# A graph-attention kernel: the projection matrices loaded in another order, bias sums moved to VectorE, and A made from f16 halves

### Which function is being tuned?

```python
# x: 3327 x 512, adj: 3327 x 3327 of 0 and 1, W_q, W_k, W_v: 512 x 512, all f32
q = x @ W_q.T + b_q
k = x @ W_k.T + b_k
v = x @ W_v.T + b_v
z = (1 / sqrt(512)) * (q @ k.T)
spare_z = z * adj
spare_z = where(spare_z == 0, -10000, spare_z)
out = relu(softmax(spare_z, axis=1) @ v)
result = layernorm(x + out)            # eps 1e-5, no scale or shift
```

### What does the change do?

W_v is loaded right after the first chunk of x, ahead of W_q and W_k; the two bias vectors are loaded through ScalarE's queue; W_k comes in four pieces. x has four slots in place of two, the two new ones in memory that the transposed probabilities use later. VectorE forms the row sums of W_q weighted by b_k, and of W_k weighted by b_q, over the four groups of 128 rows, and TensorE adds over the partitions with a matrix of ones (for c) or a column of ones (for g_bias). W_q and W_k are split into f16 halves in chunks 4 to 11 of the V stage, and A is made as three f16 matmuls for each pair of groups in place of one f32 matmul. The dot of x with c runs two chunks behind where it ran. The loop of the V stage is written out.

```diff
-        pT = [sbuf(f"pT{b}", [P, 2, chunks[b], P], f16) for b in range(BLOCKS)]
+        pT_all = sbuf("pT", [P, 2 * P * sum(chunks)], f16)
+        pT = [pT_all[:, b * 2 * BLK:b * 2 * BLK + 2 * P * chunks[b]].rearrange("p (h c r) -> p h c r", h=2, r=P)
+              for b in range(BLOCKS)]
...
-        bk_rows = stage[0][:, :, :].rearrange("p h n -> p (h n)").bitcast(f32).rearrange("p (k n) -> p k n", k=KD)
+        wk_halves = pT_all[:, 0:2 * KD * D].rearrange("p (k h n) -> p k h n", k=KD, h=2)
+        wq_high = probs[0][:, KD * D:KD * D + KD * D // 2].bitcast(f16).rearrange("p (k n) -> p k n", k=KD)
+        wq_low = adj_t[1][:, KD * D:KD * D + KD * D // 2].bitcast(f16).rearrange("p (k n) -> p k n", k=KD)
+        x_slot = [x_in[0], x_in[1]] + [pT_all[:, 2 * KD * D + 2 * D * i:2 * KD * D + 2 * D * (i + 1)].bitcast(f32)
+                                       for i in range(2)]
+        SLOTS = len(x_slot)
+        c_part, g_part = (stage[i][:, :, :].rearrange("p h n -> p (h n)").bitcast(f32) for i in range(2))
+        ones = g_full[:, 0, :]
...
+        WK_STEP, WQ_STEP, G_PART_STEP = 4, 8, 12
...
+                load_x(c, c % SLOTS, [(x_transposed, c + 1 - SLOTS), (r_dot, c + 1 - SLOTS)])
+
+
+            load_chunk(0)
+            for m in range(KD):
+                sp.dma_start(wv_in[:, m, :], w_v[m * P:(m + 1) * P, :]).then_inc(wv_loaded[m], 16)
+            load_chunk(1)
             for m in range(KD):
                 sp.dma_start(wq_in[:, m, :], w_q[m * P:(m + 1) * P, :]).then_inc(wq_loaded[m], 16)
+            load_chunk(2)
+            load_chunk(3)
             for m in range(KD):
-                sp.dma_start(wv_in[:, m, :], w_v[m * P:(m + 1) * P, :]).then_inc(wv_loaded[m], 16)
+                sp.dma_start(wk_in[:, m, :], w_k[m * P:(m + 1) * P, :]).then_inc(wk_loaded[m], 16)
             sp.dma_start(bv_rows[:, :], b_v.rearrange("(a n) -> a n", a=1).broadcast_to([P, D])
                          ).then_inc(bv_loaded, 16)
-            load_chunk(2, 0)
-            load_chunk(3, 1)
-            sp.dma_start(wk_in, w_k.rearrange("(k p) n -> p k n", p=P)).then_inc(wk_loaded, 16)
-            with sp.Fori(2, PAIRS - 1) as p:
-                load_chunk(2 * p, 0)
-                load_chunk(2 * p + 1, 1)
-            load_chunk(TILES - 2, 0)
-            load_chunk(TILES - 1, 1)
+            for c in range(SLOTS, TILES):
+                load_chunk(c)
...
+            columns = "(k p) -> p k"
+            act.dma_start(bk_cols[:, :], b_k.rearrange(columns, p=P), allow_slow_non_contiguous=True
+                          ).then_inc(biases_loaded, 16)
+            act.dma_start(bq_cols[:, :], b_q.rearrange(columns, p=P), allow_slow_non_contiguous=True
+                          ).then_inc(biases_loaded, 16)
+            take_transposed_x(0)
             for k in range(KD):
                 act.wait_ge(wv_transposed, k + 1)
                 copy(WvT[:, k, 0, :], w_bank[k][:, :], WV_SCALE).then_inc(wvT_high, 1)
-            prepare_pair(0)
-            with act.Fori(1, PAIRS - 1) as p:
-                prepare_pair(p)
+            for c in range(TILES - 2):
+                take_transposed_x(c + 1)
+                if c == 1:
+                    take_c()
+                if c > 0:
+                    finish_r(c - 1)
+                take_v(c)
+                if c in range(WK_STEP, WK_STEP + KD):
+                    k = c - WK_STEP
+                    act.wait_ge(wk_loaded[k], 16)
+                    copy(wk_halves[:, k, 0, :], wk_in[:, k, :], WQK_SCALE).then_inc(wk_high_ready, 1)
+                if c in range(WQ_STEP, WQ_STEP + KD):
+                    k = c - WQ_STEP
+                    act.wait_ge(wq_loaded[k], 16)
+                    copy(wq_high[:, k, :], wq_in[:, k, :], WQK_SCALE).then_inc(wq_high_ready, 1)
...
-                copy(A[:, k, 0, :], w_bank[k][:, :], A_SCALE).then_inc(a_high, 1)
+                copy(A[:, k, 0, :], w_bank[k][:, :], A_SCALE / WQK_SCALE ** 2).then_inc(a_high, 1)
...
-            take_transposed_x(TILES - 1, 1)
-            finish_r(TILES - 1, 1)
-            take_v(TILES - 2, 0)
+            take_transposed_x(TILES - 1)
+            for c in range(TILES - 3, TILES):
+                finish_r(c)
+            take_v(TILES - 2)
             take_g(0, 0)
             take_g(0, 1)
-            take_v(TILES - 1, 1)
+            take_v(TILES - 1)
...
-            nc.vector.memset(bk_rows[:, :, :], 1.0).then_inc(bk_rows_ready, 1)
+            nc.vector.memset(ones, 1.0).then_inc(ones_ready, 1)
 
             nc.vector.memset(stage_last[:, :, width[-1]:], 0.0)
-            dve.wait_ge(bk_rows_ready, 1)
-            dve.wait_ge(biases_loaded, 32)
-            for k in range(KD):
-                nc.vector.tensor_scalar(bk_rows[:, k, :], bk_rows[:, k, :], bk_cols[:, k:k + 1], None, ALU.mult
-                                        ).then_inc(bk_rows_ready, 1)
...
+            def add_weights(part, ready, w, loaded, columns, k):
+
+                dve.wait_ge(loaded[k], 16)
+                if k == 0:
+                    nc.vector.tensor_scalar(part, w[:, k, :], columns[:, k:k + 1], None, ALU.mult).then_inc(ready, 1)
+                else:
+                    dve.wait_ge(ready, k)
+                    nc.vector.scalar_tensor_tensor(out=part, in0=w[:, k, :], scalar=columns[:, k:k + 1], in1=part,
+                                                   op0=ALU.mult, op1=ALU.add).then_inc(ready, 1)
+
+            take_transposed_x(0)
             for k in range(KD):
                 dve.wait_ge(wvT_high, k + 1)
                 nc.vector.scalar_tensor_tensor(out=WvT[:, k, 1, :], in0=w_bank[k][:, :], scalar=WV_SCALE,
                                                in1=WvT[:, k, 0, :], op0=ALU.mult, op1=ALU.subtract
                                                ).then_inc(wvT_low, 1)
-            prepare_pair(0)
-            with dve.Fori(1, PAIRS - 1) as p:
-                prepare_pair(p)
+            take_transposed_x(1)
+            dve.wait_ge(biases_loaded, 32)
+            nc.vector.tensor_tensor_reduce(out=bk_bq[:, :], in0=bk_cols[:, :], in1=bq_cols[:, :], scale=1.0, scalar=0.0,
+                                           op0=ALU.mult, op1=ALU.add, accum_out=c_bias_part[:, :]
+                                           ).then_inc(c_bias_part_ready, 1)
+            for k in range(KD):
+                add_weights(c_part, c_part_ready, wq_in, wq_loaded, bk_cols, k)
+            for c in range(TILES - 2):
+                if c > 0:
+                    take_transposed_x(c + 1)
+                if c == 1:
+                    dve.wait_ge(c_ready, 2)
+                if c > 0:
+                    dot_r(c - 1)
+                take_v(c)
+                if c in range(WK_STEP, WK_STEP + KD):
+                    k = c - WK_STEP
+                    dve.wait_ge(wk_high_ready, k + 1)
+                    nc.vector.scalar_tensor_tensor(out=wk_halves[:, k, 1, :], in0=wk_in[:, k, :], scalar=WQK_SCALE,
+                                                   in1=wk_halves[:, k, 0, :], op0=ALU.mult, op1=ALU.subtract
+                                                   ).then_inc(wk_low_ready, 1)
+                if c in range(WQ_STEP, WQ_STEP + KD):
+                    k = c - WQ_STEP
+                    dve.wait_ge(wq_high_ready, k + 1)
+                    nc.vector.scalar_tensor_tensor(out=wq_low[:, k, :], in0=wq_in[:, k, :], scalar=WQK_SCALE,
+                                                   in1=wq_high[:, k, :], op0=ALU.mult, op1=ALU.subtract
+                                                   ).then_inc(wq_low_ready, 1)
+                if c in range(G_PART_STEP, G_PART_STEP + KD):
+                    add_weights(g_part, g_part_ready, wk_in, wk_loaded, bq_cols, c - G_PART_STEP)
...
             pe.wait_ge(identity_ready, 4)
-            for c in range(2):
-                transpose_x(c, c)
-
-
-            pe.wait_ge(bk_rows_ready, 1 + KD)
-            for k in range(KD):
-                pe.wait_ge(wq_loaded[k], 16)
-                nc.tensor.matmul(o_bank[0][:, :], bk_rows[:, k, :], wq_in[:, k, :], start=(k == 0), stop=(k == KD - 1))
-            for k in range(KD):
-                last = nc.tensor.matmul(o_bank[1][:, 0:1], bk_rows[:, k, :], bq_cols[:, k:k + 1], start=(k == 0),
-                                        stop=(k == KD - 1))
-            last.then_inc(c_product, 1)
-
-
...
-
-            prepare_pair(0)
-            with pe.Fori(1, PAIRS - 1) as p:
-                prepare_pair(p)
-
-
-            pe.wait_ge(wk_loaded, 16)
+            transpose_x(1)
+            v_rows(0)
+            pe.wait_ge(ones_ready, 1)
+            pe.wait_ge(c_bias_part_ready, 1)
+            nc.tensor.matmul(w_bank[1][:, 0:1], ones, c_bias_part[:, :], start=True, stop=True)
+            pe.wait_ge(c_part_ready, KD)
+            nc.tensor.matmul(w_bank[0][:, :], ones, c_part, start=True, stop=True).then_inc(c_product, 1)
+            for c in range(1, TILES - 2):
+                transpose_x(c + 1)
```

(153 more changed lines are left out.)

### What did one profiled run look like?

One profiled execution on the slowest core, in us unless ns is written; L12 is line 12 of the kernel. 1 busy time (PEld: TensorE's weight loads), 2 busy tenths in 40 slices (PEclk: granted clock), 3 DMA queues, 4 the chain that ended last, 5 costly groups with the idle time before them and its releaser, 6 DMA issues.

```text
span 1068.5 us, 15479 instructions
## 1 busy us (share of the span) xinstructions
PE 1051.4 (98%) x5348; PEld 530.7 (50%) x5348; DVE 595.2 (56%) x1132; ACT 439.2 (41%) x1026; POOL 15.1 (1%) x34
## 2 busy tenths in 40 slices
PE   7999999999999999999999999999999999999997
PEld 4555554454454544544545445445445454454443
DVE  4663575655646465456555564664564646545651
ACT  3442455424453453254334533542444345325430
POOL 0000000000000000000000000000000000000000
PEclk9999999999999999999999999999999999999999
DMA  5222244434544345254434452543454434526262
GB/s 181 85 84 98 85 107 116 118 97 99 131 108 113 84 108 137 62 134 109 126 76 130 103 132 59 135 120 87 101 136 108 104 92 108 137 60 134 48 119 49
DMA packets 196816, 112.77 MB, mean 106 GB/s; under 512 B 181820, under 2 KB 181820, under 8 KB 193465
## 3 DMA queue, kind: packets, MB, share of 16 engines
q1 hardware_dynamic: 196792, 112.46, 42.1%
HBM read 61.32 MB, written 6.81 MB: 64 GB/s over the span
## 4 chain that ended last, share of the span: by engine, by line
issue 99%; POOL 0%; POOLq 0%; DVE 0%
POOL rstd L306 0%; POOLq L304 0%; POOLq L306 0%; DVE y L565 0%; POOL identity L298 0%; POOL identity L302 0%; POOLq L302 0%; POOL eps L300 0%; POOL minus_half L299 0%; POOLq L759 0%
## 5 line engine op out<-in xcount | busy, mean ns | idle before, releaser
L511 DVE SCALAR_TENSOR_TENSOR probs<-bank,r_all,adj_t 128x512 f32<-128x512 f32 (+1 forms) x182 | 129.7, 712 | 367.7 <-PE bank L615 367.6
L613 PE MATMUL bank<-xT,G 128*128 128x512 f16 (+1 forms) x728 | 265.5, 365 | 2.1 <-DVE G L500 2.1
L615 PE MATMUL bank<-xT,G 128*128 128x512 f16 (+1 forms) x728 | 265.6, 365 | 0.0
L614 PE MATMUL bank<-xT,G 128*128 128x512 f16 (+1 forms) x728 | 265.5, 365 | 0.0
L613 PE MATMUL bank<-V,pT 128*128 128x512 f16 x676 | 256.2, 379 | 0.0
L615 PE MATMUL bank<-V,pT 128*128 128x512 f16 x676 | 256.2, 379 | 0.0
L614 PE MATMUL bank<-V,pT 128*128 128x512 f16 x676 | 256.2, 379 | 0.0
L385 ACT ACTIVATE probs<-probs,exp_bias 128x512 f32<-128x512 f32 (+1 forms) x182 | 123.3, 678 | 287.0 <-DVE exp_bias L528 287.0
L312 ACT ACTIVATE stage<-probs 128x512 f16<-128x512 f32 x156 | 98.2, 630 | 81.7 <-DMA pT<-stage 75.4
L515 DVE SCALAR_TENSOR_TENSOR probs<-probs 128x512 f32<-128x512 f32 (+1 forms) x182 | 119.0, 654 | 6.3
L522 DVE TENSOR_REDUCE mins<-probs 128x1 f32<-128x512 f32 (+1 forms) x182 | 116.5, 640 | 0.3
(11 more groups left out here) (67 smaller groups left out, 658.5 us busy)
## 6 DMA issues: line engine op xcount, KB each, us to landing
adj_t<-in_adj_dram SPq DMA_DIRECT2D x25, 1663.5 KB, 7.4
x_in<-in_x_dram SPq DMA_DIRECT2D x50, 256.0 KB, 2.7
out_dram<-y SPq DMA_DIRECT2D x25, 256.0 KB, 2.4
pT<-stage SPq DMA_TRANSPOSE x156, 3.1
adj_t<-in_adj_dram SPq DMA_DIRECT2D x1, 1455.6 KB, 8.7
probs<-in_L_gnn_W_q_dram SPq DMA_DIRECT2D x4, 256.0 KB, 4.2
adj_t<-in_L_gnn_W_v_dram SPq DMA_DIRECT2D x4, 256.0 KB, 5.2
adj_t<-in_L_gnn_W_k_dram SPq DMA_DIRECT2D x1, 1024.0 KB, 7.8
```

The lines of the kernel that those rows point to most:

```text
L511: nc.vector.scalar_tensor_tensor(out=u, in0=score_bank[SCORE_BANK[BLOCKS * odd + b]][:, 0:w], scalar=r_all[:, bass.ds(t, 1)], in1=adj_t[od ...
L613: nc.tensor.matmul(dst, lhs[0], rhs[0], start=(j == 0), stop=False)
L614: nc.tensor.matmul(dst, lhs[0], rhs[1], start=False, stop=False)
L615: return nc.tensor.matmul(dst, lhs[1], rhs[0], start=False, stop=(j == n - 1))
```

### How fast was the old version?

| what | value |
|---|---|
| time, median of 3 runs | 1071.31 us (1070.37 to 1072.49) |
| the profiled execution: its own time, its span | 1070.32 us, 1068.5 us |
| TensorE busy | 1051.4 us, 98% of the span |
| VectorE busy | 595.2 us, 56% |
| ScalarE busy | 439.2 us, 41% |
| granted TensorE clock, mean of the span | 0.997 of full speed |
| TensorE busy in 0 to 5 us, 5 to 10 us | 1.09 us, 4.20 us |
| TensorE busy in 15 to 20 us, 25 to 30 us | 3.49 us, 3.58 us |
| VectorE busy in 60 to 80 us (V stage) | 12.06 us |
| one 128x512 operation: VectorE on PSUM, ScalarE | 0.69 us, 0.60 us |

### Did it help?

Change in run time: -0.61%.

The changed kernel takes 1064.52 us (median of 5 runs, 1063.44 to 1066.32) where the kernel before takes 1071.31 us (5 runs, 1070.21 to 1072.49): a ratio of 0.9939, 95% interval 0.9928 to 0.9950. It is 6.8 us faster; 11.3 us had been forecast, with a range that ended at 1064.5. The profiled execution of the changed kernel took 1063.44 us and has a span of 1061.6 us, against 1068.5 us before.

The account below looks back on a forecast made before the run. The prediction took TensorE, busy 98% of the span, to bound the kernel. Its terms, 4 (start) + 1.6 (slots) + 2.6 (g_bias) + 3.5 (A), about 11.5 us, gave 1059.9 us; it predicted 1060 us, range 1056.5 to 1064.5.

Parts of the forecast that it names:

- TensorE bounds the kernel, so time saved ahead of the main loop comes off the end: Whole kernel: TensorE is 98% busy and feeds the main loop without gaps; the change acts only in the first 110 us.
- A saves 3.5 us: A, after g_bias: 32 f32 passes of 13.8 us become 48 f16 matmuls of 10.3 us, 3.5 us saved.
- g_bias saves 2.6: g_bias, after the V stage's chunks: 3.5 us becomes eight small passes of about 0.9 us, 2.6 us saved.
- VectorE gets one more operation of 0.7 us beside about 2.05 of 3.02 us; that fits, so it costs nothing: V stage, chunks 4 to 15: VectorE's added 0.7 us operation fits in each 3.02 us chunk, at no cost.
- Four slots should recover most of the 1.8 us of waits for x: V stage, 23 chunks: 71.3 us against 69.5 at a 3.02 us pace; four slots were to save 1.6 us.
- The start saves 4 us: Start, to the second chunk's transposes: from 19.09 to about 15 us with W_v first, 4 us saved.
- The rival, a lower clock through several chunks: V stage: early gaps keep TensorE's clock low, six chunks would cost 15 us, ending near 1075 us; chance of slower 0.02.

### Why was the prediction right in direction and wrong in size?

The main cause of the measured outcome: the change takes 2.6 us off the start, 2.7 off g_bias and 3.5 off A on TensorE, which bounds the kernel, and gives 3.5 us back in the V stage, whose 23 chunks take 74.8 us in place of 71.3. The V stage slows because the weight operations put into twelve of its chunks lengthen a loop between VectorE and ScalarE from 2.74 to 3.34 us, beyond TensorE's 3.03 a chunk, and because four slots for x leave its loads no slack. With the finish of r put last in ScalarE's order and six slots, 22 of those chunks fell from 71.8 to 66.6 us, TensorE's own pace, and the kernel took 1060.17 us.

The three gains less the loss come to 5.2 us (from the unrounded starts). The two profiled spans lie 6.9 us apart, and the other 1.7 us is a fall of TensorE's clock after A, which the profile of the kernel before has and that of the changed kernel has not. So the terms of the prediction, 11.7 us together (it wrote 11.5, and 11.3 in its 1060 us), were missed by more than the measured 6.8 us suggests.

- **TensorE bounds the kernel, so time saved ahead of the main loop comes off the end: right.** The stretch after A took 959.1 us in the profiles of the changed kernel and 959.2 us in three of the four kernels tried.
- **A saves 3.5 us: right** (13.8 to 10.4 us). **g_bias saves 2.6: right** (3.5 to 0.8).
- **"VectorE gets one more operation of 0.7 us beside about 2.05 of 3.02 us; that fits, so it costs nothing": this is the step that failed.** Busy time was added up, and that part holds: in such a chunk VectorE is busy 2.5 us. But the time around the loop counts, and it holds ScalarE's two operations with the hand-overs: VectorE stood 0.84 us in each chunk, waiting for ScalarE's copy of V, which stood behind the finish of r, which waited for VectorE's dot. With only ScalarE's order changed, the same work went round in 3.02 us. With six slots alone TensorE itself ran at 3.33 to 3.35 us a chunk, the loop's pace. With A put back to f32 and the halves left out, the V stage won 2.8 us back.
- **"Four slots should recover most of the 1.8 us of waits for x": wrong.** The same diff runs the dot two chunks later, and a slot is free only after its dot, so the lead of a load over its use stayed at about 3 us, and fell to 2.4 to 2.7 us in the weight chunks, while a load takes 2.7 us in the median. Six slots did away with every wait for x but the first and took 2.4 us out of 22 chunks.
- **The start saves 4 us: the mechanism was right, the size was not (2.6).** VectorE had to do W_v's low halves, x's, and the sums before TensorE could go on, as told. But the transposes of W_v, expected to be done near 7 to 8 us, took 3.9 us (5.41 to about 9.3), not the 1.9 of before. Moved to the start, they fall where TensorE runs at half its later pace: four transposes of x take 1.06 us right behind them and 0.60 us from 16.52 on, and the kernel before shows the same, with 1.09 and 1.11 us ahead of 7 us. The prediction named the lower clock level there, yet its 7 to 8 us leave no room for it; the profile's clock column reads 1.00 in that stretch, so the level is inferred from the durations. Then TensorE stood 2.5 us for the sums, and chunk 2 began at 16.5, not 15.
- **The rival, a lower clock through several chunks, didn't come about as told**; a milder form did. In two of five profiles of the new start (both edits; A in f32) TensorE ran one chunk at the lower level, at a price of 1.5 to 1.7 us.

How much of the V stage's loss is the loop's and how much the loads' can't be split cleanly: apart, the two edits took 1.2 and 2.4 us out, and together 5.2. Each figure rests on one profile, and which loads land late differs from one to the next.

### What carries over to other kernels?

Before work is put into an engine's free time, follow the loop that its stream makes with the other engines in one period, hand-overs and waits included, and compare that with the period of the bounding engine; the busy share says nothing on it. A small operation that waits for a late result belongs behind the copies that others wait for. Slots give lead only if the last reader of a slot keeps its place: count the time from the release to the next use, and set it against the slowest landing seen, not the median.

### What did the runs show of the hardware?

**The clock fell after short waits, in some executions only.** TensorE stands for 2.2 to 2.5 us before the sums of W_q in all kernels with the new start, and for about 2 us near 155 us in all kernels. In the profiled execution of the kernel with both edits the granted clock fell after the first of these (stretch, then busy and instructions of each engine, then clock, DMA share, GB/s):

```profile
12.00:15.00 3.00, 1.18 (x7) 0.64 (x5) 2.65 (x7) 0.60 (x1) 0.00 (x0) 1.00 1.05 389
15.00:17.00 2.00, 1.31 (x3) 0.60 (x4) 1.23 (x2) 0.00 (x0) 0.00 (x0) 0.86 0.78 294
17.00:19.00 2.00, 2.00 (x9) 1.11 (x8) 0.44 (x1) 1.07 (x3) 0.00 (x0) 0.50 0.00 0
19.00:21.00 2.00, 2.00 (x9) 0.86 (x8) 0.86 (x3) 0.08 (x2) 0.00 (x0) 0.78 0.15 8
```

Half speed is the 1.2 GHz level. The changed kernel, with the same wait, kept 1.00 in each of these stretches. Before, the clock fell after the later wait:

```profile
158.00:160.00 2.00, 0.07 (x1) 0.07 (x2) 2.00 (x5) 0.00 (x0) 0.00 (x0) 1.00 0.04 7
160.00:162.00 2.00, 2.00 (x6) 0.74 (x7) 1.90 (x6) 0.00 (x0) 0.00 (x0) 0.57 0.67 124
162.00:164.00 2.00, 2.00 (x6) 0.70 (x5) 0.04 (x1) 1.89 (x5) 0.00 (x0) 0.58 0.96 171
```

The two profiles with this later fall (before; the finish of r last) take 960.8 and 960.9 us after A, the four without it 959.1 to 959.2: a fall costs about 1.7 us. So that much of the 6.9 us between the two profiled spans is not shown to be the change's. The medians, 6.8 us apart, may hold such a part too: eight runs of the kernel before had mean granted clocks of 0.994 to 0.997 (median 0.995), the five of the changed kernel 0.995 to 0.998 (median 0.997), and 0.002 of 1064 us is about 2 us, an estimate. Whether the change makes such falls rarer is not shown. The Trainium skill, page "TensorE: Matmul & The Clock Gate", section "HAM oscillation — how this bites in real kernels", says that a wait between bursts of matmuls can make the clock fall back, so that the next burst starts slow; the traces agree, and add that nearly the same wait (2.2 to 2.5 us) did so in two of five profiles, and the later one (2.1 us) in two of six.

**A load of x landed late now and then.** From issue to landing it took 2.7 us in the median, but from issue to the transposes that waited for it chunk 21 in the changed kernel needed 4.8 us (74.36 to 79.15), chunk 13 with the finish of r last 4.8 us (47.59 to 52.40), and one load before 4.5 us (25.29 to 29.76). What makes it late stays open.
